# A graph kernel: the first node stage moved into the streaming stage, one block a turn

## The edit

In the branch for regular inputs the node stage is gone as a stage of its own. In turn q of the streaming stage, from the eighth, the engines also work on block q - 8: means and transposes in that turn, the first layer and the first normalization one turn later, the second normalization two turns later, projections and stores three turns later. After the last turn five more follow with node work alone. Two checks join those that decide whether the input is regular. The diff, cut to its core:

```diff
-                stage_sums(nc, sh, x, in_sum, out_sum)
+                stage_sums(nc, sh, x, w, in_sum, out_sum)
             with nc.Else():
                 general_aggregate(nc, sh, src, dst, x, attr_cols, w, in_sum, out_sum)
-            stage_first_nodes(nc, sh, x, w, in_sum, out_sum)
+                stage_first_nodes(nc, sh, x, w, in_sum, out_sum)
...
+def run_sum_blocks(eng, turns, values, counts=(), dmas=(), several=()):
+    def one(q, slot_work, more, nodes, sums=True, loop=False):
+        bp = BlockPass(eng, q, FIRST_LAG, counts, dmas, several) if nodes else None
+        turns(Pass(eng, q, **values) if loop else Pass(eng, q), slot_work, more, bp, sums)
+    one(0, True, True, False)
+    with eng.Fori(1, FIRST_LAG) as q:
+        one(q, True, True, False, loop=True)
+    for q in range(FIRST_LAG, FIRST_LAG + 4):
+        one(q, True, True, True)
+    with eng.Fori(FIRST_LAG + 4, SLOT_TURNS - 1) as q:
+        one(q, True, True, True, loop=True)
+    one(SLOT_TURNS - 1, True, False, True)
     with eng.Fori(SLOT_TURNS, TURNS - 1) as q:
+        one(q, False, False, True, loop=True)
+    one(TURNS - 1, False, False, True)
+    for q in range(TURNS, BLOCKS + FIRST_LAG + 3):
+        one(q, False, False, True, sums=False)
...
         # TensorE
+            def turns(it, slot_work, more, bp, sums):
                 for k in range(SLOTS):
                     if slot_work:
                         for g in GROUPS_AT[k]:
                             slot_sums(it, g)
+                    if bp and k == 0:
+                        at_block(bp, first_layer, -1)
+                        at_block(bp, qkv, -3)
+                    if bp and k == 2:
+                        at_block(bp, turn_terms)
+                        at_block(bp, turn_normed, -2)
+                    if sums:
+                        sums_of(it, k)
...
         # ScalarE
+            def turns(it, slot_work, more, bp, sums):
+                if bp:
+                    at_block(bp, lambda it, d: norm2.roots(act, eps, it, d), -2)
+                    at_block(bp, means)
+                    at_block(bp, lambda it, d: norm1.roots(act, eps, it, d), -1)
+                    at_block(bp, turned_out)
+                    at_block(bp, normed_out, -2)
...
         # VectorE
+            def counts_of(it, d):
+                wait(dve, inverted, it.before(d))
+                dve.tensor_scalar(count[:, 0:1], in_sum[:, block_of(it, d), D], 1.0, 2.0, ALU.max, ALU.mult)
+                dve.tensor_scalar(count[:, 1:2], out_sum[:, block_of(it, d), D], 1.0, 2.0, ALU.max, ALU.mult)\
+                    .then_inc(counted, 1)
+                wait(dve, counted, it.after(d))
+                wait(dve, mean_set, it.before(d))
+                dve.reciprocal(inv[:], count[:]).then_inc(inverted, 1)
+
+            def first_sum(it, d):
+                wait(dve, first_made, it.after(d))
+                wait(dve, y_set[0], it.before(d))
+                dve.tensor_tensor(first[:], mid_ps[:, 0, :], b_all[:], ALU.add).then_inc(first_set[0].sem, 1)
+                norm1.moments(dve, it, d)
+
+            def y_of(it, d):
+                wait(dve, norm_set[0], it.before(d))
+                norm1.rescale(dve, it, d)
+                norm2.moments(dve, it, d)
+
+            def qkv_sum(it, d):
+                wait(dve, qkv_made, it.after(d))
+                wait(dve, q_stored, it.before(d, 16))
+                wait(dve, kv_stored, it.before(d, 48))
+                dve.tensor_tensor(qkv_out[:], qkv_ps[:], b_qkv[:], ALU.add).then_inc(qkv_set, 1)
+
+            def turns(it, slot_work, more, bp, sums):
...
+                    if sums:
+                        add(it, k, *windows[2 * k:2 * k + 2])
+                        go_ahead(it, last, k, spread, 2)
+                    if bp and k == 0:
+                        wait(dve, sum_added[SLOTS - 1], it.before() if sums else TURNS)
+                        wait(dve, slot_added[-1], it.before() if slot_work else SLOT_TILES)
+                        at_block(bp, counts_of)
+                    if bp and k == 1:
+                        at_block(bp, first_sum, -1)
+                        at_block(bp, lambda it, d: norm2.rescale(dve, it, d), -2)
+                        at_block(bp, qkv_sum, -3)
+                    if bp and k == 3:
+                        at_block(bp, y_of, -1)
```

More of the change, by code:

```diff
@@ L62 @@
 LOWS = 8
+FIRST_LAG = 2 * SLOTS
+COLLECT_TURN = SLOTS * QUAD
+LAST_LAG = 11
+NEXT_BLOCKS = TURNS - FIRST_LAG
 HIGHS = -(-BLOCKS // LOWS)
@@ L286, in __init__ @@
         self.regular = scope.sb("regular", [1, 1], I32)
+        self.late = scope.sb("late", [1, 4])
         self.in_tab = dram(nc, "in_tab", (NODES_PAD, ROW))
@@ L348, in stage_tables @@
         fault = sc.sb("fault", [P, 1])
-        worst = sc.sb("worst", [1, 1])
+        next_first = sc.sb("next_first", [1, NEXT_BLOCKS, 1], I32)
+        next_block = sc.sb("next_block", [1, NEXT_BLOCKS], I32)
+        behind = sc.sb("behind", [1, NEXT_BLOCKS])
         src_f = sc.sb("src_f", [P, groups, P])
@@ L385, in _ @@
                              [:, :, 0:QUAD * P:QUAD * P - 1]).then_inc(ends_in, 16)
+            with nc.allow_non_contiguous_dma(reason="one number of each turn"):
+                sp.dma_start(next_first[:], dst[1:1 + EDGES_PAD].rearrange("(o t e) -> o t e", o=1, e=SLOTS * QUAD * P)
+                             [:, FIRST_LAG:TURNS, 0:1]).then_inc(after_in, 16)
             sp.dma_start(dst_after[:], dst[1 + CROWD:1 + CROWD + EDGES_PAD].rearrange("(g p e) -> p g e", p=P, e=P))\
@@ L469, in _ @@
             dve.tensor_reduce(fault[:], faults[:], AX.X, ALU.max).then_inc(checks, 1)
+            dve.tensor_scalar(next_block[:], next_first[:, :, 0], 7, None, ALU.arith_shift_right).then_inc(checks, 1)
+            dve.wait_ge(checks, 13)
+            dve.tensor_tensor(behind[:], next_block[:], iota_i[0:1, 0:NEXT_BLOCKS], ALU.is_le).then_inc(checks, 1)
+            dve.wait_ge(checks, 14)
+            dve.tensor_reduce(sh.late[:, 1:2], behind[:], AX.X, ALU.max)
             dve.wait_ge(fault_turned, 1)
-            dve.tensor_reduce(worst[:], ps[0][0:1, 0, :], AX.X, ALU.max).then_inc(checks, 1)
-            dve.wait_ge(checks, 13)
-            dve.tensor_scalar(sh.regular[:], worst[:], -1.0, 1.0, ALU.mult, ALU.add).then_inc(checks, 1)
+            dve.tensor_reduce(sh.late[:, 0:1], ps[0][0:1, 0, :], AX.X, ALU.max)
         @block.tensor
@@ L654, in stage_places @@
         begin = sc.sb("begin", [P, BLOCKS])
+        bound = sc.sb("bound", [1, 2, BLOCKS])
+        over = sc.sb("over", [1, 2, BLOCKS])
+        worst = sc.sb("worst", [1, 1])
         end_col = sc.sb("end_col", [P, 1])
@@ L659, in stage_places @@
         tile_no = sc.sb("tile_no", [P, SLOT_TILES], I32)
-        passed = sc.sb("passed", [P, SLOT_TILES], BF16)
+        passed = digit_b
         pairs_ps = sc.ps("pairs_ps", (P, OCTET, LOWS))
@@ L745, in _ @@
             dve.wait_ge(split, 4)
[L746 removed]
+            dve.tensor_copy(digit_b[:, 0:TILES], high_i[:]).then_inc(split, 1)
             dve.wait_ge(split, 5)
@@ L792, in _ @@
             then(dve.tensor_scalar(cols.base[:, 0], begin[:], float(P), None, ALU.mult))
+            for i, (tiles_of, lag) in enumerate(((GROUP_TURN, FIRST_LAG), (COLLECT_TURN, LAST_LAG))):
+                ins = dve.tensor_scalar(bound[:, i], sh.iota[0:1, 0:BLOCKS], float(tiles_of), float(tiles_of * lag),
+                                        ALU.mult, ALU.add)
+            then(ins)
+            then(dve.tensor_tensor(over[:], end[0:1, None, :].to_broadcast([1, 2, BLOCKS]), bound[:], ALU.is_gt))
+            then(dve.tensor_reduce(sh.late[:, 2:4], over[:], AX.X, ALU.max))
+            then(dve.tensor_reduce(worst[:], sh.late[:], AX.X, ALU.max))
+            then(dve.tensor_scalar(sh.regular[:], worst[:], -1.0, 1.0, ALU.mult, ALU.add))
             dve.wait_ge(end_turned, 1)
@@ L986, in slot_rows, with __init__, at_block, block_of @@
     return slice(r, r + HALF_TURN * P) if isinstance(it.q, int) else bass.ds(r, HALF_TURN * P)
[L989 to L996, removed]
-    with eng.Fori(SLOT_TURNS, TURNS - 1) as q:
-        turns(Pass(eng, q, **values), False, False)
-    turns(Pass(eng, TURNS - 1), False, False)
-def stage_sums(nc, sh, x, in_sum, out_sum):
+class BlockPass:
+    def __init__(self, eng, q, lag, counts=(), dmas=(), several=()):
+        self.turn, self.eng, self.whole = q, eng, isinstance(q, int)
+        self.block = Pass(eng, q - lag if self.whole else eng.snap(q - lag), counts, dmas, several)
+def at_block(bp, part, d=0):
+    if not bp.whole or 0 <= bp.block.q + d < BLOCKS:
+        part(bp.block, d)
+def block_of(it, d, size=1):
+    b = it.q * size + d * size
+    return slice(b, b + size) if isinstance(it.q, int) else bass.ds(b, size)
+def run_sum_blocks(eng, turns, values, counts=(), dmas=(), several=()):
[10 more added lines that the diff above has]
+    one(SLOT_TURNS - 1, True, False, True)
+    with eng.Fori(SLOT_TURNS, TURNS - 1) as q:
```

(194 more changed lines are left out.)

8 lines of the change are left out of this document (3 added, 5 removed).

## The program it belongs to

```python
agg_s2d = _mean_aggregate(x[src], dst, n)      # sum over edges / max(count, 1)
agg_d2s = _mean_aggregate(x[dst], src, n)
y = _layernorm(x + x @ W_self + b_self + 0.5 * (agg_s2d @ W_s2d + b_s2d) + 0.5 * (agg_d2s @ W_d2s + b_d2s))
x_norm = layernorm(y) * g1 + be1
q, k, v = x_norm @ Wq + bq, x_norm @ Wk + bk, x_norm @ Wv + bv
...                                            # scores, softmax by target, messages, feed-forward, layernorm
```

## Where the time went without the edit

| | before |
|---|---|
| median of three runs | 9667.13 us |
| profiled execution, its time | 9670.79 us |
| its span | 9668.8 us |
| busy: GpSimd (POOL) | 6699.3 us, 69% |
| busy: TensorE matmul (PE) | 5712.2 us, 59% |
| busy: VectorE (DVE) | 5496.6 us, 57% |
| busy: ScalarE (ACT) | 1000.3 us, 10% |
| VectorE in 3000 to 4000 us | 698.17 us busy |
| GpSimd in 3000 to 4000 us | 755.90 us busy |

### Its profile

One profiled execution on the slowest core, in us unless ns is written; L12 is line 12 of the kernel. 1 busy time (PEld: TensorE's weight loads), 2 busy tenths in 40 slices (PEclk: granted clock), 3 DMA queues, 4 the chain that ended last, 5 costly groups with the idle time before them and its releaser, 6 DMA issues. The chain is left out here.

```text
span 9668.8 us, 130702 instructions
## 1 busy us (share of the span) xinstructions
PE 5712.2 (59%) x27621; PEld 4854.8 (50%) x27622; DVE 5496.6 (57%) x17892; ACT 1000.3 (10%) x2907; POOL 6699.3 (69%) x6835
## 2 busy tenths in 40 slices
PE   4877788875666666655655555555534444444467
PEld 3776677764555555554434444444333333333356
DVE  5555555555666666664567677767643333333334
ACT  0111111110000000003411111111100000000024
POOL 3777777776777777773277777777677777777721
PEclk6566666666777777776777777777755555555568
DMA  7444454453444444433566666666622222222231
GB/s 186 132 133 132 131 132 132 132 132 102 113 114 114 113 113 113 113 98 98 153 150 156 158 156 156 158 157 156 149 51 52 52 52 52 52 52 52 51 36 32
DMA packets 1182216, 1067.59 MB, mean 110 GB/s; under 512 B 283939, under 2 KB 1018615, under 8 KB 1181383
## 3 DMA queue, kind: packets, MB, share of 16 engines
q1 hardware_dynamic: 964951, 613.82, 24.9%
q0 software_dynamic: 217216, 453.23, 18.5%
HBM read 764.78 MB, written 301.69 MB: 110 GB/s over the span
## 5 line engine op out<-in xcount | busy, mean ns | idle before, releaser
L1803 POOL DMA_INDIRECT d_rows<-messages,d_idx x1764 | 1681.5, 953 | 579.1 <-issue 527.8
L869 POOL DMA_INDIRECT slot_tab<-p_rows,p_slot_idx x1664 | 1638.9, 985 | 521.3 <-issue 437.8
L1550 POOL DMA_INDIRECT b_qs<-q_tab,b_gat_idx x1664 | 1635.8, 983 | 508.2 <-issue 445.0
L1045 POOL DMA_INDIRECT a_xs<-x,a_gat_idx x1664 | 1572.9, 945 | 534.8 <-issue 446.2
L1819 PE MATMUL d_sum_ps<-d_rows,d_hot 128*128 128x128 f32 x3528 | 909.5, 439 | 1351.3 <-DMA d_rows<-messages,d_idx 916.6
L1819 PEld LDWEIGHTS d_sum_ps<-d_rows,d_hot 128*128 128x128 f32 x3528 | 785.4, 328 | 1475.4 <-issue 1434.4
L1842 DVE TENSOR_TENSOR s_work<-s_work,d_sum_ps 128x128 f32 x1764 | 506.4, 287 | 1364.0 <-PE d_sum_ps L1819 1173.4
L1568 PE MATMUL b_kv_ps<-b_win,b_hot_t 128*128 128x256 f32 x3328 | 1118.5, 506 | 171.6 <-DVE b_hot_t L1681 135.0
L1072 PE MATMUL a_slot_ps<-a_slots,a_slot_hot 128*128 128x132 f32 x3528 | 714.6, 354 | 791.4 <-DVE a_slot_hot L1116 697.8
L1568 PEld LDWEIGHTS b_kv_ps<-b_win,b_hot_t 128*128 128x128 f32 x3328 | 857.4, 266 | 380.5 <-DVE b_hot_t L1681 165.2
L1072 PEld LDWEIGHTS a_slot_ps<-a_slots,a_slot_hot 128*128 128x128 f32 x3528 | 600.3, 249 | 891.8 <-issue 487.0
(11 more groups left out here) (231 smaller groups left out, 7774.9 us busy)
## 6 DMA issues: line engine op xcount, KB each, us to landing
a_slots<-slot_tab SPq DMA_DIRECT2D x196, 594.0 KB
p_attr_t<-edge_attr SPq DMA_DIRECT2D x416, 256.0 KB, 2.9
messages<-b_message SPq DMA_DIRECT2D x416, 256.0 KB, 2.6
p_rel<-rel_rows SPq DMA_DIRECT2D x416, 128.0 KB
b_rel<-rel_rows SPq DMA_DIRECT2D x416, 128.0 KB, 4.0
b_win<-kv_win SPq DMA_DIRECT2D x416, 128.0 KB, 3.9
d_rows<-messages,d_idx POOLq DMA_INDIRECT x1764, 2.5
slot_tab<-p_rows,p_slot_idx POOLq DMA_INDIRECT x1664
```

Of the source, the lines that this page charges most:

```text
L869: pool.indirect_dma_start(sh.slot_tab, bass.IndirectOffsetOnAxis(ap=slot_idx[:, k, u:u + 1], axis=0), rows[:, k, u, :], None).then_inc(sca ...
L1045: pool.indirect_dma_start(xs[:, k, u, 0:D], None, x, bass.IndirectOffsetOnAxis(ap=gat_idx[:, k, u:u + 1], axis=0)).then_inc(gathered[k], 16)
L1550: pool.indirect_dma_start(qs[:, k % 4, u, :], None, sh.q_tab, bass.IndirectOffsetOnAxis(ap=gat_idx[:, k % 4, u:u + 1], axis=0)).then_inc(g ...
L1803: pool.indirect_dma_start(rows[:, k, u, :], None, sh.messages, bass.IndirectOffsetOnAxis(ap=idx[:, k, u:u + 1], axis=0)).then_inc(gathered ...
```

## Forecast, written ahead of the run

It took GpSimd's gathers and a VectorE without slack to bound the kernel at once. 9667 - 360 (node stage) + 450 (block work) - 15 (lead) + 10 (setup) = 9752 us; predicted 9750, between 9620 and 9850.

## Measured

Run time went up by 0.89%.

| | before | after |
|---|---|---|
| median | 9666.44 us (4 runs) | 9752.15 us (4 runs, 9746.46 to 9759.22) |
| ratio | | 1.0089, 95% interval 1.0072 to 1.0107 |
| profiled span | 9668.8 us | 9757.4 us |
| busy: VectorE | 5496.6 us | 5565.8 us |

A forecast was written before the change was run, and what follows sets the result against it.

The forecast's parts named there:

- VectorE had no slack: Streaming stage: VectorE's turn of 19.97 us shows about 6 us of gaps, none ending on another engine, so no slack.
- The rival: Streaming stage: block operations fit VectorE's gaps, GpSimd keeps 20 us a turn, kernel near 9320 us; chance of faster 0.25.
- The block costs 5 us a turn: VectorE, turns from the eighth: thirteen small operations 3.2 us, seven waits of 0.15 us, register work 0.8; 450 us over 90 turns.
- Part of it is register work that hides behind a long operation and no longer does: VectorE's turns with block work: register work now hides behind smaller operations, estimated at 0.8 us a turn.
- GpSimd is at its own limit too: Streaming stage: GpSimd issues 1664 gathers at 1.26 us each, about 20.1 us for the 16 of a turn.
- Of the 429 us between the two gather streams 70 stay, 360 go: Removed node stage, between last streaming gather and attention gathers: 70 us stay for five drain turns and stage change.
- The gathers run 15 us ahead: Streaming stage: gathers may run ahead of VectorE, taking some 15 us off the added 450 us.
- setup adds 10 us: Setup of the changed kernel: 10 us more.

## Afterwards

### Why the prediction was right, and which of its terms were not

The forecast was 9750 us, slower by 0.9%; 9752.15 were measured. The main cause of the measured outcome is that VectorE had next to no slack in the streaming stage, where it writes the gather indices that GpSimd waits for, and that the node work put on it there lengthened each of its turns from 19.97 to 25.61 us. Over the 90 turns that also have slot work this is 508 us; the stretch of the gathers grew by 492, and the end of the separate node stage gave only 390 back.

- *VectorE had no slack, since none of its gaps ended on another engine.* Right, to within some 0.2 us a turn. One more operation a quad (an equality of 128x512) in the kernel before, with nothing else added, made the turn 1.63 us longer and the kernel 165 us slower; a copy from PSUM in its place, which holds up no gather, made the kernel 148 us slower. With VectorE's block operations alone left out of the changed kernel it took 9502.5 us; with the block work of TensorE and ScalarE left out instead, 9752.15, no change. SyncE's loads and stores of each block were in both runs and were not taken away by themselves.
- *The rival, that the gaps of VectorE are partly slack, so that the kernel ends near 9320 us.* It fell with the same runs. Idle time of 6 us in a turn of 20 looked like room; it went on waits of VectorE for its own results and on its instructions that leave no busy time. By the program these are loads of block numbers into registers, the arithmetic on the turn's counts, branches and semaphores, here called register work; the profile doesn't tell them apart.
- *The block costs 5 us a turn: 3.2 of operations, 1 of waits between them, 0.8 of register work.* The sum was 0.64 us too small, and its parts were off. From the timeline, operations with their waits are 3.8 us (4.2 in the forecast) and the gaps they open about 2.0 (0.8 in the forecast), less some 0.1 saved elsewhere. The register work was the mis-sized term, an estimate that no row had priced: with all of VectorE's block operations left out, the turn was still 2.67 us longer than before the change. (That is an upper bound, with twelve semaphore instructions that stood in for the operations' own signals.)
- *Part of it is register work that hides behind a long operation and no longer does.* Right, and larger than thought: with the 0.69 us one-hot operation moved behind the block's small operations, and no instruction added, the turn fell to 24.07 us and the kernel to 9620.7, 0.54% faster than before. So it was the order on VectorE that decided on which side of zero this change came out. The Trainium skill, page "Perfetto Trace Analysis", section "Sequencer Loop", says that an engine's sequencer pushes engine instructions into a queue and carries out control instructions itself; this run agrees with it, since 1.54 us a turn came from order alone.
- *GpSimd is at its own limit too, with 20.1 us for 16 gathers.* Its gathers did stand at 1.25 us throughout before the change, also in the last turns, which have no slot work: there VectorE was busy for 28 us of 100 instead of 70, and GpSimd for 75.6 as before. So the 16 gathers took about 20 us at either load of VectorE, and by these rows a lighter VectorE alone would not have shortened the stage before the change; no run made VectorE lighter in the other turns.
- *Of the 429 us between the two gather streams 70 stay, 360 go.* Mis-sized: 431.0 us before, 40.8 after, so 390 went. The five drain turns, which hold node work alone, and the change of stage take 40.8 us together.
- *The gathers run 15 us ahead, and setup adds 10 us.* The 508 us less the measured 492 are 16; the first gather came 3.4 us later than before.

That the total was hit within 3 us is luck, owed to errors that offset each other: 57 us too little for the gathers' stretch (435 for 492), 30 too little for the stage removed, 7 too much for setup, and 17 us that later stages gave back, which nothing in the forecast had (9752 + 57 - 30 - 7 - 17 = 9755; the profiled span is 9757.4).

### What to carry to other kernels

An engine with 30% idle time can be full: look at what ends each gap, and if none ends on another engine and every turn repeats the same gaps, expect added work to lengthen the turn. By how much depends on where it stands: four long operations of 2.44 us together cost 1.63 us a turn, since register work moved behind them, while the block's small operations of 3.8 us cost 5.64, and most of the difference is register work that came out from behind a long one. On an engine that loads registers in its loop, put the long operation last before the loads; here that was worth 1.5 us in a turn of 25.6, and decided whether the change paid. When a stage is merged into a loop, set its price on the loop's pacing engine, loop instructions included, against the span of the stage removed.

### What the runs showed that was not expected

- GpSimd falls into step with VectorE without a wait. With one more equality of 128x512 a quad on VectorE in the kernel before, gathers of 1.10 to 1.46 us instead of 0.94 took up the whole 1.6 us of the longer turn, and the wait for indices was 12.8 us in 1000. All 184 long gathers of that stretch start 0.05 to 0.27 us after an equality with both inputs in SBUF (0.55 or 0.69 us long) began, and the later in it they start, the shorter they are: 1.45 us at 0.05, 1.39 at 0.1, 1.10 at 0.26. Gathers that start 0.5 us or more after it began take 0.94, and so do all 52 that start during the copy out of PSUM, 0.02 to 0.26 us after it began, in the run with that copy in its place. In the kernel before, too, 253 of 802 gathers start in an equality, but all of them within 0.04 us of its start or in its last third, and none is held. A mean of 1044 ns beside a median of 944 was the sign.
- An added operation cost less than its length: four of 0.69 us, 0.61 from start to start, made a turn only 1.63 us longer, mostly since register work moved behind them.
- In the stages behind the change the median gather takes 944 ns in the changed kernel (947 with VectorE's block operations left out) and 952 in the kernel before, with and without extra work. Of the 16.8 us that the later stages gave back, 11.5 are in the last stage of gathers (1764 of them: 2237.0 us from first to last before, 2225.5 after) and 3.8 in the attention stage, so they may come from there; why the median differs is open.
